# Expert choice of the first four batches made two batches earlier, its stores spread over the attention, and the residual loaded into its own place

### Which function is being tuned?

```python
    x = L0_attn_x                                    # (8, 256, 256)
    mod = (_silu(L0_c) @ L0_wmod).reshape(L0_c.shape[0], 6, 1, -1)
    sa, ca, ga, sb, cb, gb = (mod[:, 0], mod[:, 1], mod[:, 2], mod[:, 3], mod[:, 4], mod[:, 5])
    ...
    h = _layernorm(x, axis=-1) * (1 + ca) + sa
    x = x + ga * _L0_attn_ref(h, L0_attn_w_qkv, L0_attn_w_o)
    h = _layernorm(x, axis=-1) * (1 + cb) + sb
    x = x + gb * _L0_ffn_ref(h, L0_ffn_gate_w, L0_ffn_w_gate, L0_ffn_w_up, L0_ffn_w_down, L0_ffn_shgate_w, L0_ffn_shw_gate, L0_ffn_shw_up, L0_ffn_shw_down)

    # attention
        scores = jnp.einsum('bhqd,bhkd->bhqk', q, k) / jnp.sqrt(jnp.float32(D_HEAD))
        probs = jax.nn.softmax(scores, axis=-1)
        values = jnp.einsum('bhqk,bhkd->bhkd', probs, v)
        ...
        out = jnp.einsum('bsf,fh->bsh', values, w_o)
    # experts
        logits = jnp.einsum('td,ed->te', xf.astype(jnp.float32), gate_w)
        probs = jax.nn.softmax(logits.astype(jnp.float32), axis=-1)
        weights, indices = jax.lax.top_k(probs, K)
        weights = (weights / weights.sum(-1, keepdims=True)).astype(x.dtype)
        ...
        h = jax.nn.silu(g) * u
        out = jnp.einsum('teh,ehd,te->td', h.astype(jnp.float32), w_down.astype(jnp.float32), combine.astype(jnp.float32))
        sgate = jax.nn.sigmoid(xf @ shgate_w)[:, None]
        sh = jax.nn.silu(xf @ shw_gate) * (xf @ shw_up) @ shw_down
        out = out + (sgate * sh).astype(jnp.float32)
```

### What does the change do?

The tokens are chosen in three groups: the 8 tiles of batches 0 to 3 in batch 5, the 4 tiles of batches 4 and 5 in batch 7, and the 4 of batches 6 and 7 between the items. The 16 stores of the first group are issued one a step, in steps 9 to 15 of batch 5 and 0 to 8 of batch 6; the 8 of the second in batch 7, two a step. The parts of the choice, of the lists and of the rows back are cut finer and put in other places. Two shared tiles, no longer three, go ahead of the first list, and three ahead of the second. The residual x is loaded for all batches into x1 once the modulations are out of that space, and its old buffer now holds what of the choice must last; constants are loaded early and the lists are cleared by batch 4. The loops on all engines end three batches before the end, not one.

```diff
+    GROUPS = ((0, 8), (8, 4), (12, 4))
+    GROUP = max(n for _, n in GROUPS)
...
-    LEAD, MID = 3, 2
+    LEAD, MID = 2, 3
...
-        x_res = at("x_res", [P, TT, D], EA + 30720)
+        KEPT = EA + 30720
+        zeros = at("zeros", [P, P], KEPT)
+        upper_raw = at("upper_raw", [P, P], KEPT + 512)
+        sel = at("sel", [P, 2, NT, E], KEPT)
+        weight = at("weight", [P, 2, NT], KEPT + 1024)
+        sgate = at("sgate", [P, NT], KEPT + 1152)
+        row = at("row", [P, 2, NT], KEPT + 1216)
+        row_i = at("row_i", [P, 2, NT], KEPT + 1344, I32)
+        upper = at("upper", [P, P], KEPT + 1472, F32R)
...
+        consts = at("consts", [P, C_COLS], EA + 46976)
+        vectors = at("vectors", [P, 13, E], EA + 47616)
...
-        CHOICE_STEPS = {3: (0,), 5: (1, 2), 6: (3, 4)}
+
+        CHOICE_IN = {B - 3: 0, B - 1: 1}
+        CHOICE_STEPS = {3: (0,), 5: (1, 2), 6: (3, 4, 5), 8: (6,)}
         EXP_STEP = 4
         RANK_STEP = 7
         PLACE_STEP = 8
-        LIST_STEPS = {9: (0,), 10: (1,)}
+        LIST_STEPS = {9: (0, 1), 10: (2, 3), 11: (4, 5)}
         SHARED_STEPS = {8: 0, 9: 1}
         EG_STEPS = {10: (0,), 11: (1,), 12: (2, 3), 13: (4,), 14: (5,), 15: (6,), NH: (7,)}
         ED_STEPS = {NH + 1: (0, 1), NH + 2: (2,), NH + 3: (3, 4), NH + 4: (5,), NH + 5: (6, 7)}
         EG_POOL = 5
-        SCATTER_STEPS = {9: 1, 10: 1, 15: 2, NH: 2, NH + 1: 2, NH + 2: 2, NH + 3: 3, NH + 4: 3, NH + 5: 4}
+        SCATTER_STEPS = {(B - 3, h): 1 for h in range(PLACE_STEP + 1, NH)}
+        SCATTER_STEPS |= {(B - 2, h): 1 for h in range(PLACE_STEP + 1)}
+        SCATTER_STEPS |= {(B - 1, h): n for h, n in ((9, 2), (10, 2), (15, 2), (NH, 2))}
...
-        CHOICE_AT = {(7, 1): 0, (8, 1): 1, (9, 1): 2, (10, 1): 3, (11, 1): 4}
+        CHOICE_AT = {(7, 2): 0, (8, 1): 1, (9, 0): 2, (10, 0): 3, (11, 0): 4, (12, 0): 5, (16, 2): 6}
         EXP_AT = 7
-        RANK_AT = 12
-        PLACE_AT = 13
-        LIST_AT = {(14, 1): 0, (15, 1): 1}
-        OUT_ROWS_AT = {(17, 1): 0, (18, 1): 1}
+        RANK_AT = 13
+        PLACE_AT = {(14, 1): 0, (15, 0): 1}
+        LIST_AT = {(15, 2): 0, (16, 0): 1, (17, 0): 2, (18, 0): 3, (19, 0): 4, (20, 0): 5}
+        OUT_ROWS_AT = {(21, 0): 0, (22, 0): 1, (23, 0): 2, (24, 0): 3, (25, 0): 4}
...
             sp.wait_ge(mod_out, 2)
             sp.dma_start(modd[:, 0:2 * D], tokens[0:B].rearrange("p k d -> p (k d)")).then_inc(modd_done, 16)
             sp.dma_start(modd[:, 2 * D:3 * D], rowbuf[0:B, 0, :]).then_inc(modd_done, 16)
+            for b in range(B):
+                sp.dma_start(x1[:, TT * b:TT * (b + 1), :], x_v[b]).then_inc(x1_in, 16)
             sp.wait_ge(modd_done, 32)
             modulation_rows(0)
+            sp.dma_start(upper_raw[:], upper_in).then_inc(upper_in_done, 16)
+            sp.dma_start(consts[:], consts_in).then_inc(consts_done, 16)
             sp.wait_ge(xn_tr, 2)
             sp.dma_start(x_ln[:], x_v[2]).then_inc(x_in, 16)
             sp.wait_ge(zeros_done, 1)
             clear_rows(0)
-            sp.wait_ge(x1_done, 1)
-            sp.dma_start(x_res[:], x_v[1]).then_inc(xres_in, 16)
             clear_rows(1)
-            with sp.Fori(2, B - 1) as b:
+            with sp.Fori(2, B - 3) as b:
                 sp.wait_ge(xn_tr, b + 1)
                 sp.dma_start(x_ln[:], x_v[b + 1]).then_inc(x_in, 16)
                 sp.wait_ge(h2_done, b - 1)
                 modulation_rows(b - 1)
-                sp.wait_ge(x1_done, b)
-                sp.dma_start(x_res[:], x_v[b]).then_inc(xres_in, 16)
-                clear_rows(b)
+                clear_rows(2 * b - 2)
+                clear_rows(2 * b - 1)
+            for b in range(B - 3, B - 1):
+                sp.wait_ge(xn_tr, b + 1)
+                sp.dma_start(x_ln[:], x_v[b + 1]).then_inc(x_in, 16)
+                sp.wait_ge(h2_done, b - 1)
+                modulation_rows(b - 1)
             sp.wait_ge(h2_done, B - 2)
             modulation_rows(B - 2)
-            clear_rows(B - 1)
 
             def when_dead(end):
                 sp.wait_ge(v_made, UNITS - NH + heads_under(end))
 
-            when_dead(MISC)
-            sp.dma_start(consts[:], consts_in).then_inc(consts_done, 16)
-            sp.dma_start(upper_raw[:], upper_in).then_inc(consts_done, 16)
             when_dead(SD_AT)
             sp.dma_start(sg_raw[:], sh_gu).then_inc(sgd_in[0], 16)
             when_dead(EG_AT)
...
             def y_transposes(b):
-                if isinstance(b, int) and b == B - 2:
-                    pe.wait_ge(rank_read, 1)
+                if isinstance(b, int) and b + 1 in CHOICE_IN:
+                    pe.wait_ge(rank_read, CHOICE_IN[b + 1] + 1)
...
             def ranks(w):
 
-                first, n = ((0, NT0), (NT0, NT - NT0))[w]
+                first, n = GROUPS[w]
                 pe.wait_ge(sel_done, w + 1)
-                if w:
-                    pe.wait_ge(lg_done, B)
-                else:
-                    pe.wait_ge(upper_done, 1)
-                    pe.wait_ge(lg_done, B - 2)
+                pe.wait_ge(lg_done, (first + n) // TT)
+                pe.wait_ge(upper_done, 1)
                 ps = bank[7][:, 0:(n + 1) * E].rearrange("p (t e) -> p t e", t=n + 1)
-                nc.tensor.matmul(ps[:, 0:n, :], upper[:], sel_r[:, first:first + n, :], start=True, stop=False,
+                nc.tensor.matmul(ps[:, 0:n, :], upper[:], sel_r[:, 0:n, :], start=True, stop=False,
                                  skip_group_check=True)
                 for s in range(1, n + 1):
-                    k = min(n - 1, n - s) if s == 1 else n + 1 - s
-                    mm = nc.tensor.matmul(ps[:, s:s + k, :], ones[:], sel_r[:, first:first + k, :], start=False,
-                                          stop=False, skip_group_check=True)
-                mm = nc.tensor.matmul(ps[:, n:n + 1, :], ones[:], sel_r[:, first + n - 1:first + n, :], start=False,
-                                      stop=True, skip_group_check=True)
-                mm.then_inc(rank_made, 1)
+                    k = n - 1 if s == 1 else n + 1 - s
+                    nc.tensor.matmul(ps[:, s:s + k, :], ones[:], sel_r[:, 0:k, :], start=False, stop=False,
+                                     skip_group_check=True)
+                nc.tensor.matmul(ps[:, n:n + 1, :], ones[:], sel_r[:, n - 1:n, :], start=False, stop=True,
+                                 skip_group_check=True).then_inc(rank_made, 1)
...
-            with pe.Fori(2, B - 1) as b:
+            with pe.Fori(2, B - 3) as b:
                 for h in range(NH):
                     step(b, h)
-            for h in range(NH):
-                step(B - 1, h)
-                if h == RANK_STEP:
-                    ranks(0)
+            for b in range(B - 3, B):
+                for h in range(NH):
+                    step(b, h)
+                    if b in CHOICE_IN and h == RANK_STEP:
+                        ranks(CHOICE_IN[b])
...
             def residual1(b):
                 dve.wait_ge(y_tr, b + 1)
-                dve.wait_ge(xres_in, 16 * (b + 1))
-                nc.vector.tensor_tensor(x1[:, bass.ds(TT * b, TT), :], x_res[:], tr, ALU.add).then_inc(x1_done, 1)
+                dve.wait_ge(x1_in, 16 * B)
+                rows = x1[:, bass.ds(TT * b, TT), :]
+                nc.vector.tensor_tensor(rows, rows, tr, ALU.add).then_inc(x1_done, 1)
...
+                def first_of(k):
+                    s = sel[:, k, q, :]
+                    link(gate_chain, red(rk, s, AX_X, ALU.max))
+                    link(gate_chain, tt(s, s, wide(rk), ALU.is_equal))
...
                 elif part == 2:
-                    dve.wait_ge(consts_done, 32)
+                    if w == 0:
+                        dve.wait_ge(consts_done, 16)
+                        dve.wait_ge(xs_clear, 16 * E)
                     largest(0, pr)
+                elif part == 3:
+                    first_of(0)
                     link(gate_chain, nc.vector.scalar_tensor_tensor(mk, sel[:, 0, q, :], -2.0, pr, ALU.mult, ALU.add))
-                elif part == 3:
+                elif part == 4:
                     largest(1, mk)
-                    if w == 0:
-                        dve.wait_ge(xs_clear, 16 * E)
-                    tt(sel_r[:, q, :], sel[:, 0, q, :], sel[:, 1, q, :], ALU.add).then_inc(sel_done, 1)
-                else:
-                    tt(total[:, q], top[:, 0, q], top[:, 1, q], ALU.add)
-                    link(gate_chain, ts(rank[:, q], ex[:, :, E], 1.0, None, ALU.add))
-                    nc.vector.reciprocal(sgate[:, q], rank[:, q])
-                    link(gate_chain, nc.vector.reciprocal(total[:, q], total[:, q]))
-                    tt(weight[:, :, q], top[:, :, q], total[:, q].unsqueeze(1).to_broadcast([P, 2, n]),
+                elif part == 5:
+                    first_of(1)
+                    tt(sel_r[:, 0:n, :], sel[:, 0, q, :], sel[:, 1, q, :], ALU.add).then_inc(sel_done, 1)
...
+            def rows_for(w, part):
+
```

(209 more changed lines are left out.)

72 lines of the change are left out of this document (27 added, 45 removed).

### What does the profiler show before the change?

How to read it: one execution, slowest core, us unless ns; L and a number is a source line. 1 busy time by engine, 2 the same in 40 slices (tenths; PEclk the granted TensorE clock), 3 DMA queues, 4 the chain that set the end, 5 groups by cost and what they waited for, 6 DMA issues and landing times.

```text
span 767.9 us, 17435 instructions
## 1 busy us (share of the span) xinstructions
PE 692.2 (90%) x5372; PEld 677.3 (88%) x5372; DVE 562.2 (73%) x1412; ACT 436.5 (57%) x1328; POOL 380.9 (50%) x474
## 2 busy tenths in 40 slices
PE   5988999999999999999999999898555987999980
PEld 5888999999999999999999999898455976999980
DVE  5999778868868877877886887868633567554488
ACT  3877666666666666666666666556442553555440
POOL 3667554655565465565556556437775003000673
PEclk9999999999999999999999999978956899999995
DMA  7635004100400400400130044123233233342243
GB/s 249 180 111 167 3 1 116 36 2 19 120 14 0 137 14 0 126 24 0 36 100 14 0 123 126 46 79 102 76 107 145 70 96 111 98 124 77 78 138 122
DMA packets 74863, 61.18 MB, mean 80 GB/s; under 512 B 4576, under 2 KB 69232, under 8 KB 74808
## 3 DMA queue, kind: packets, MB, share of 16 engines
q1 hardware_dynamic: 71736, 52.11, 22.6%
q0 software_dynamic: 3072, 8.39, 3.3%
HBM read 32.28 MB, written 28.21 MB: 79 GB/s over the span
## 4 chain that ended last, share of the span: by engine, by line
PE 72%; DVE 15%; POOL 5%; issue 5%; DMA 1%; ACT 1%; SPq 0%; DVEq 0%; POOLq 0%; ACTq 0%
PE bank L493 50%; PE bank L678 5%; PE bank L680 4%; PE bank L679 4%; POOL xs L1550 2%; PE bank L735 2%; PE bank L626 2%; PE bank L627 2%; DVE probs L1122 2%; DVE psum L1129 2%; DVE smax L1113 1%; PE bank L697 1%; DVE qk_lo L1107 1%; POOL probs L1491 1%; DVE y L1435 1%
## 5 line engine op out<-in xcount | busy, mean ns | idle before, releaser
L493 PE MATMUL bank<-h_hi,wq_hi 128*128 (+1 forms) x768 | 222.8, 290 | 3.0 <-DVE h_lo L979 3.0
L493 PE MATMUL bank<-h_hi,wq_lo 128*128 (+1 forms) x768 | 220.2, 287 | 0.0
L493 PE MATMUL bank<-h_lo,wq_hi 128*128 (+1 forms) x768 | 220.1, 287 | 0.0
L1497 POOL TENSOR_TENSOR psum_lo<-psum,psum_hi 128x256 fp32r<-128x256 f32 x128 | 96.2, 752 | 140.3 <-ACT psum_hi L794 140.3
L493 PEld LDWEIGHTS bank<-h_hi,wq_hi 128*128 128x128 f32 x768 | 150.2, 196 | 3.4 <-issue 3.4
L493 PEld LDWEIGHTS bank<-h_hi,wq_lo 128*128 128x128 f32 x768 | 150.5, 196 | 0.0
L493 PEld LDWEIGHTS bank<-h_lo,wq_hi 128*128 128x128 f32 x768 | 150.4, 196 | 0.0
L1129 DVE SCALAR_TENSOR_TENSOR psum<-probs,rinv 128x256 f32<-128x256 f32 x128 | 96.1, 750 | 30.4 <-POOL probs L1491 29.3
L812 ACT ACTIVATE probs<-bank,smax 128x256 f32<-128x256 f32 x256 | 118.1, 470 | 0.0
L794 ACT ACTIVATE qsum<-bank 128x256 f32<-128x256 f32 x128 | 48.8, 381 | 113.9 <-PE bank L627 113.9
L1503 POOL TENSOR_TENSOR o_lo<-vals,o_hi 128x256 fp32r<-128x256 f32 x128 | 95.0, 742 | 24.3 <-ACT o_hi L794 24.2
(11 more groups left out here) (205 smaller groups left out, 1763.4 us busy)
## 6 DMA issues: line engine op xcount, KB each, us to landing
xs<-zeros SPq DMA_DIRECT2D x8, 2048.0 KB, 9.6
wraw<-in_w_qkv SPq DMA_DIRECT2D x48, 128.0 KB, 2.7
xg<-xs SPq DMA_DIRECT2D x39, 128.0 KB, 2.0
ys<-y_ring SPq DMA_DIRECT2D x39, 128.0 KB, 1.7
eg_raw<-in_w_gu SPq DMA_DIRECT2D x8, 352.0 KB, 3.1
x_ln<-in_x SPq DMA_DIRECT2D x8, 256.0 KB, 6.6
wraw<-in_w_o SPq DMA_DIRECT2D x16, 128.0 KB, 3.2
x_res<-in_x SPq DMA_DIRECT2D x8, 256.0 KB, 2.9
```

The source lines that it names most:

```text
L493: mm = nc.tensor.matmul(dst, lhs[k][i], rhs[k][j], start=start and k == 0 and m == 0, stop=stop and k == n - 1 and m == 2, skip_group_chec ...
L1497: nc.gpsimd.tensor_tensor(psum_lo[:, r, :], psum[:, r, :], f32(psum_hi[:, r, :]), ALU.subtract).then_inc(psum_lo_done, 1)
```

### How long did it take before?

| | before |
|---|---|
| median of 3 runs | 769.33 us (768.56 to 771.5) |
| the profiled execution | 769.67 us, span 767.9 us |
| TensorE busy | 692.2 us, 90% |
| VectorE busy | 562.2 us, 73% |
| ScalarE busy | 436.5 us, 57% |
| GpSimd busy | 380.9 us, 50% |

### What did the forecast say?

The prediction took TensorE to bound six of eight batches and GpSimd's queue of stores the drain. 17 us for the drain plus 1 for the items less 5 for choice and stores made 13 us: 756 us, between 747 and 765.

### Did it help?

New time over old: 0.9849, so faster.

| | before | after |
|---|---|---|
| median | 768.94 us (766.33 to 771.5) | 757.28 us (755.93 to 757.9) |
| ratio | 1 | 0.9849, 95% interval 0.9822 to 0.9876 |
| span of the profiled execution | 767.9 us | 755.8 us |
| TensorE busy | 692.2 us, 90% | 685.7 us, 91% |
| VectorE busy | 562.2 us, 73% | 566.4 us, 75% |

A forecast was written before the change was run, and what follows sets the result against it.

The forecast's parts named there:

- The drain: Behind the attention: 18 of 20 stores leave GpSimd's queue, 20 us less on the path, 16 to 18 us gained.
- The stores in the attention: Batches 5 and 6: the 16 stores meet a GpSimd that idles 26 of 60 us and cost 1 us.
- The feared case: Attention batches: each store delays the probabilities by 1.24 us, 20 us over 16 steps; about 779 us; slower had chance 0.05.
- The second choice: Sixth batch (batch 5): it now carries a choice too, counted as a loss of 4 us.
- The last batch's choice: Last batch (batch 7): it keeps its present cost, 2.3 us of idle TensorE and about 4.6 us of lost speed.
- The items: Expert blocks: finer parts may give 1 or 2 us of TensorE's 7 us idle; a later list takes some back.

### Why was the prediction right in its sum and wrong in three of its terms?

The forecast was 756 us, 13 us less; the kernel takes 757.28 us, 11.7 less. That it came so close is in part luck, as two errors of 6 us cancelled. The main cause is the one named: 16 indirect stores left the drain behind the attention, where GpSimd's queue was the path. With the stores alone put back there and the choice left early, the kernel took 766.04 us, and with these 16 stores left out altogether 750.08 us. They cost 16.0 us in the drain and 7.2 us in the attention, and the difference, 8.8 us, is three quarters of the gain.

**The drain, right, and a little short.** Of 20 us of GpSimd's queue 16 to 18 were counted as gained. From the last head's row maxima to the fifth item the kernel takes 36.08 us instead of 50.83, 14.75 less, and 51.98 with the stores put back, 15.9 more. GpSimd's busy time there falls from 31.47 to 13.49 us. TensorE's waits there for GpSimd's splits fall from 13.6 to 6.6 us, and the 3.6 us for the first gather of expert rows go. The price of a store, 0.95 to 1.0 us, is about that of issuing it: GpSimd is busy with one for 0.97 us before and 1.01 after in the median, while the data land 2.9 and 2.5 us after the start. The Trainium skill, in "Perfetto Trace Analysis" under "DMA Instruction — SWDGE (GPSIMD)", says that the profiler ends such an instruction when the last descriptor is written, not when the data have moved; the trace agrees, with 1.01 us against a median of 2.5 us to the landing.

**The stores in the attention, mis-sized.** The prediction gave them 1 us because GpSimd idled 26 of 60 us. They cost 6.7 us in the trace and 7.2 by the medians, 0.45 us each on the mean; eight of them, nearly all in batch 5, cost 5.1 alone. The step that failed is to take the idle share of an engine as room. Of GpSimd's idle time in one batch, 28 of 63.6 us, 17.0 stand ahead of the split of the sums, 6.9 ahead of the probabilities and 3.8 ahead of the split of the values. A store issued behind the split of the sums can only use the last two, and both are used up. The rest of the stores' time made VectorE wait 12.1 us for the probabilities, where it had waited 2.6, and VectorE had 13 us of 64 to spare. The feared case, in which each store costs its full 1.24 us, did not come: a good half was absorbed.

**The second choice, a little cheaper.** Counted at 4 us, it holds batch 5 up by 4.28 us; with no stores behind it 1.8 us of that is made good within the next sixteen steps, so that 2.5 us remain.

**The last batch's choice, missed.** The prediction had it cost what it did. It fell by 6.12 us, from 24.29 to 18.17. With 12 tiles put back into one group in the changed kernel the same steps took 20.26 us, so that about 4 us come from the rest of the change, and 2 from the smaller group; putting only the parts of the choice back into steps 5 and 6 changed nothing with 4 tiles (18.15 us). Before, a stall of TensorE of 2.2 us was followed by 10 us of half clock; after it is 0.7 us, and the clock stays. Which of the changes beside the smaller group did this is not shown. Without this unforeseen gain the underrated stores would have brought the kernel to about 763 us, still inside the range: the sum came out because these two errors, +6 and -6 us, cancelled, and that was luck.

**The items, right in sum, both parts far too small.** A gain of 1 or 2 us less something for a later list was forecast. In items 12 to 21 the kernel gains 6.40 us: TensorE waited 4.2 us there for the low halves of turned features that VectorE delivered late among long runs of the choice, and not at all after. The order of the items changed too, and a shared tile stands there in place of one block; the two were not separated. Then, in items 21 to 25, 5.16 us are lost, and the later list is only half of the reason. The first load of the second list waits 6.2 us for the landing of the last groups' eight stores, and TensorE 2.3 us for that load, with a stretch of half clock behind it. SyncE's wait, TensorE's, and the last operation of the list, of the kernel after:

```profile
SPq L472 <- DMA xs<-hrow,row_i: 6.9, 2, 6.2
...
PE bank L703 <- DMA xg<-xs: 2.3, 1, 2.3
...
634.99 0.18 DVE L1355 TENSOR_SCALAR block_row<-found 128x22 int32<-128x22 f32 x1
```

The last of the stores starts at 632.9 us and lands about 2.5 us later, the list is complete at 635.17, and the load goes out at 636.31: either alone would have held it nearly as long. The items run ahead of the stores of the last four tiles now: these begin at 623.8 us, 8.6 us earlier than before, while items 12 to 21 are 11 to 17 us earlier. This was read from the traces and not tried by a run.

### What carries over to other kernels?

An instruction moved from a stretch that its engine bounds into one where that engine idles is not free: look where in its queue it lands, and count only the idle time between there and the engine's next wait for a result of its own earlier work. Here that was 10.7 of 28 us, and on a GpSimd that idled 44% of the time the stores still cost 45% of what they had cost in the drain. That other places in the queue would have been cheaper is a conclusion, not a measurement. When several terms of a change are of the same size, compare the traces stretch by stretch between events: a sum that comes out can hide two errors.

### What was not expected of the hardware?

A stall on TensorE can have a second price in its clock, and its length alone does not tell whether it has. Behind a wait of 2.2 us in the last batch before the change TensorE ran at half clock (1.2 GHz) from 497 to 507 us, and 22 us of busy time there were granted 0.79 on the mean. Behind waits of 1.6 us (12 tiles in the changed kernel), 1.3 us (the parts put back) and 0.7 us at the same place it stayed at 2.4 GHz. But at the first load of the second list it waited 2.3 us in the changed kernel and 2.4 with the parts put back: the mean clock of items 21 to 25 was 0.90 in the one and 1.00 in the other, and they took 16.56 and 15.06 us. With the parts put back:

```profile
633.86:648.92 15.06, 12.33 (x91) 11.82 (x90) 8.85 (x28) 6.12 (x18) 0.56 (x1) 1.00 0.34 110
```

Each of these clocks was seen in one profiled execution. So a difference of 1.5 us at such a place should not be put down to an edit on the strength of one trace.
